# Sequence LSTM: zero matmuls in the last sixteen steps and behind the last logits, last sums spread as two rounded halves

## The diff under test

Three things. The zero matmuls (`fill`) also run in the last chunk, one more a step in place of the piece of input products that is missing there, and 18 more stand behind the last logits. The matmul that spreads `last` becomes two F32R matmuls, of the row's rounded upper half and of the rounded rest, which ScalarE and VectorE write from the transposed row; the selecting columns of the identity are copied once to an F32R tile, `pick`. VectorE computes `last` before the final sums of the last chunk and no longer behind them.

```diff
--- before.py
+++ after.py
@@ -1590,6 +1590,7 @@
 CHUNK = 16
 PIECE = 8
 FILLERS = 3
+TAIL_FILLERS = 18
 WIDE = (64, B, B, P)
 ORDER = (1, 0, 2, 3)
 LN_EVERY = 6
@@ -1626,7 +1627,8 @@
         l0, g = sb("l0", [P, CHUNK, B]), sb("g", [P, CHUNK, B])
         w, part, inc = (sb(n, [P, B, CHUNK]) for n in ("w", "part", "inc"))
         fw_half, diff_half, bw_half = (sb(n, [P, 1]) for n in ("fw_half", "diff_half", "bw_half"))
-        last, lastT = sb("last", [P, B]), sb("lastT", [B, D])
+        last, lastT = sb("last", [P, B]), Halves(ctx, nc, "l_lastT", [B, D])
+        pick = ctx.enter_context(nc.sbuf_tensor("l_pick", [B, B], F32R))
 
         const_set, started = sem("const_set"), sem("started")
         stats, moments, eps_added, rstd_ready = sem("stats"), sem("moments"), sem("eps_added"), sem("rstd")
@@ -1636,6 +1638,7 @@
         fc_done, c_done, h_done = sem("fc_done"), sem("c_done"), sem("h_done")
         logits_ready, l0_ready, sums = sem("logits_ready"), sem("l0_ready"), sem("sums")
         last_turned, lastT_ready = sem("last_turned"), sem("lastT_ready")
+        last_ready, lastT_high_set = sem("last_ready"), sem("lastT_high")
         out_ready, x_done, out_turned = sem("out_ready"), sem("x_done"), sem("out_turned")
 
         def out_unit(t):
@@ -1707,7 +1710,7 @@
                         ins = pe.transpose(bank[2 * k + 1][:, i * P:(i + 1) * P], z0[k][:, i, :], res["ident"][:, :])
                     ins.then_inc(z_turned, 1)
                 pe.wait_ge(started, 1)
-                pe.wait_ge(const_set, 6)
+                pe.wait_ge(const_set, 7)
                 for n in range(0, 16, 2):
                     piece(0, n)
                 pe.wait_ge(seq_ready, T)
@@ -1741,22 +1744,25 @@
                     if c and 1 <= s <= 4:
                         logits(c - 1, s - 1)
                         extra = 1
-                    if c + 1 < NCH:
-                        fill(c + 1, s, FILLERS - extra)
+                    fill(c + 1, s, FILLERS - extra + (c + 1 == NCH))
 
                 pe.wait_ge(seq_ready, T + UNITS + 1)
                 for n in range(4):
                     logits(NCH - 1, n)
-                pe.wait_ge(sums, SUMS * NCH + 1)
+                fill(NCH, 0, TAIL_FILLERS)
+                pe.wait_ge(last_ready, 1)
                 pe.transpose(TR[0:B, 0:P], last[:, :], res["ident"][:, :]).then_inc(last_turned, 1)
+                pe.wait_ge(sums, SUMS * NCH)
+                pe.wait_ge(lastT_high_set, 1)
                 pe.wait_ge(lastT_ready, 1)
                 for b in range(B):
                     if b >= 4:
                         pe.wait_ge(x_done, b - 3)
                     o = bank[b % 4]
-                    pe.matmul(o, res["ident"][0:B, b:b + 1].broadcast_to([B, P]),
-                              lastT[:, :].unsqueeze(1).broadcast_to([B, T, D]),
-                              start=True, stop=False, skip_group_check=True)
+                    for part in (lastT.high, lastT.low):
+                        pe.matmul(o, pick[:, b:b + 1].broadcast_to([B, P]),
+                                  part[:, :].unsqueeze(1).broadcast_to([B, T, D]),
+                                  start=(part is lastT.high), stop=False, skip_group_check=True)
                     pe.matmul(o[:, (T - 1) * P:], seq[:, (T - 1) * P + 1:N + 1, b], res["ident"][:, :],
                               start=False, stop=True, skip_group_check=True).then_inc(out_ready, 1)
 
@@ -1799,7 +1805,7 @@
                 a.activation(seq[:, N, :], hz[:, N % 2, P - B:P], ACT.Copy).then_inc(seq_ready, 1)
                 first_logit(NCH - 1)
                 a.wait_ge(last_turned, 1)
-                a.activation(lastT[:, :], TR[0:B, 0:P], ACT.Copy).then_inc(lastT_ready, 1)
+                a.activation(lastT.high[:, :], TR[0:B, 0:P], ACT.Copy).then_inc(lastT_high_set, 1)
 
             @block.vector
             def _(v):
@@ -1874,7 +1880,7 @@
                 v.memset(hz[:, :, :], 0.0).then_inc(h_done, 1)
                 v.memset(cell[:, :, :], 0.0)
                 v.memset(sig_i[:, :, :], 0.0).then_inc(c_done, 1)
-                v.wait_ge(const_set, 6)
+                v.wait_ge(const_set, 7)
                 v.tensor_tensor(b_sum[0:1, :], res["b_ih"][:, :], res["b_hh"][:, :], ALU.add).then_inc(started, 1)
                 v.memset(inc[:, :, :], 0.0)
                 v.tensor_tensor(diff_half[:, :], res["fw_att"][:, :], res["bw_att"][:, :], ALU.subtract)\
@@ -1911,10 +1917,15 @@
                     if c > 1 and s == 1:
                         sums_of(c - 2, 5)
                 sums_of(NCH - 2, 5)
-                for k in range(6):
+                for k in range(5):
                     sums_of(NCH - 1, k)
+                v.wait_ge(sums, SUMS * (NCH - 1) + 5)
                 v.tensor_scalar(last[:, :], inc[:, :, CHUNK - 1], bw_half[:, 0:1], None, ALU.mult)\
-                    .then_inc(sums, 1)
+                    .then_inc(last_ready, 1)
+                sums_of(NCH - 1, 5)
+                v.wait_ge(lastT_high_set, 1)
+                v.tensor_tensor(lastT.low[:, :], TR[0:B, 0:P], lastT.high[:, :], ALU.subtract)\
+                    .then_inc(lastT_ready, 1)
                 for b in range(B):
                     v.wait_ge(out_ready, b + 1)
                     v.scalar_tensor_tensor(out=X[:, b, :, :], in0=bank[b % 4].rearrange("p (t d) -> p t d", t=T),
@@ -1939,6 +1950,7 @@
                     rsqrt(k, ves[k], mvs[k], rstds[k], T)
                 g_.wait_ge(const_set, 4)
                 g_.memset(keep[:, :, 0:1], 0.0).then_inc(const_set, 1)
+                g_.tensor_copy(pick[:, :], res["ident"][0:B, 0:B]).then_inc(const_set, 1)
                 g_.tensor_copy(wrep[:, :, :], res["W_linT"][:, :].unsqueeze(2).broadcast_to([P, 2, P]))\
                     .then_inc(const_set, 1)
                 for u in range(UNITS):
```

## The computation

```python
def _lstm(x, W_ih, W_hh, b_ih, b_hh):
    x_proj = jnp.einsum('btd,gd->btg', x, W_ih) + b_ih + b_hh
    def step(carry, xp):
        h, c = carry
        gates = xp + h @ W_hh.T
        i, f, g, o = jnp.split(gates, 4, axis=-1)
        c = jax.nn.sigmoid(f) * c + jax.nn.sigmoid(i) * jnp.tanh(g)
        h = jax.nn.sigmoid(o) * jnp.tanh(c)
        return ((h, c), h)
    _, hs = jax.lax.scan(step, (h0, c0), jnp.swapaxes(x_proj, 0, 1))
    return jnp.swapaxes(hs, 0, 1)
lstm_out = _lstm(x, W_ih, W_hh, b_ih, b_hh)
logits = jnp.einsum('bth,lh->btl', lstm_out, W_lin) + b_lin
g = jax.lax.stop_gradient(jnp.argmax(logits, axis=-1).astype(lstm_out.dtype))[..., None]
w = g * lstm_out
inc = jnp.cumsum(w, axis=1)
prefix = inc - w
suffix = inc[:, -1:, :] - inc
return 2.0 * lstm_out + prefix * fw_att + suffix * bw_att
```

## Where the time went without the edit

| what | value |
|---|---|
| median of 3 runs | 4553.38 us (4551.76 to 4555.18) |
| the profiled execution | 4552.11 us, its span 4550.2 us |
| granted TensorE clock, mean of the span | 0.97 |
| TensorE busy in the span | 4196.1 us (92%) |
| VectorE busy in the span | 2355.1 us (52%) |
| ScalarE busy in the span | 1970.7 us (43%) |
| granted clock from 2530 to 2550 us | 1.00 |
| granted clock from 2575 to 2595 us | 0.50 |
| granted clock from 2700 to 2800 us | 1.00 |

### Its profile

The page is one execution under the profiler, slowest core; times in us unless marked ns, Lnnn a source line. Parts: engine busy times, 40 slices in busy tenths (PEclk is TensorE's granted clock), DMA queues, the critical chain, the costliest instruction groups (busy, mean ns, idle before and its releaser), DMA issues. The chain is left out here.

```text
span 4550.2 us, 82234 instructions
## 1 busy us (share of the span) xinstructions
PE 4196.1 (92%) x27879; PEld 3473.1 (76%) x27879; DVE 2355.1 (52%) x9019; ACT 1970.7 (43%) x6195; POOL 308.4 (7%) x513
## 2 busy tenths in 40 slices
PE   8899998878899999999999889998777699999999
PEld 5588885556668889999999756676444488888888
DVE  3355546867743334444444345555555555555555
ACT  1144443444422235555555435556566533333332
POOL 1000000011100000000000000000222100000000
PEclk9999999999999999999999779999899899999999
DMA  5000000000000000000000000000000000000000
GB/s 160 0 1 0 0 1 0 0 1 0 0 1 0 0 1 2 2 1 2 2 1 2 1 1 0 0 0 1 1 0 0 1 6 5 5 5 3 4 5 8
DMA packets 31663, 25.00 MB, mean 5 GB/s; under 512 B 4250, under 2 KB 28882, under 8 KB 30932
## 3 DMA queue, kind: packets, MB, share of 16 engines
q1 hardware_dynamic: 30052, 20.94, 1.5%
q10 hardware_dynamic: 1392, 1.38, 0.1%
HBM read 18.12 MB, written 4.19 MB: 5 GB/s over the span
## 5 line engine op out<-in xcount | busy, mean ns | idle before, releaser
L706 PEld LDWEIGHTS psum<-r_L_W,m_hF 128*128 128x128 f32 (+1 forms) x6144 | 762.9, 191 | 110.5 <-issue 46.6
L706 PE MATMUL psum<-r_L_W,m_hF 128*128 128x128 f32 (+1 forms) x6144 | 774.1, 276 | 12.3 <-ACT m_hF L767 12.3
L1684 PE MATMUL psum<-l_hz,r_W_hhT 128*128 128x16 f32 (+2 forms) x4096 | 585.6, 278 | 7.5 <-DVE l_hz L1899 7.4
L1684 PEld LDWEIGHTS psum<-l_hz,r_W_hhT 128*128 128x128 f32 x4096 | 525.9, 194 | 15.6 <-DVE l_hz L1899 12.1
L762 ACT ACTIVATE m_gate<-psum 128x512 f32<-128x512 f32 (+1 forms) x384 | 229.3, 597 | 619.8 <-PE psum L193 618.3
L865 DVE SCALAR_TENSOR_TENSOR m_acc<-psum,m_c,m_acc 128x128 f32<-128x128 f32 x1344 | 378.6, 345 | 176.3 <-PE psum L706 168.9
L193 PE MATMUL psum<-m_z_high,m_W_high 128*128 128x512 f32 (+1 forms) x1024 | 437.9, 428 | 30.0 <-DVE m_W_low L833 15.1
L811 DVE TENSOR_TENSOR m_hF<-psum,m_gate 128x512 f32<-128x512 f32 (+1 forms) x384 | 262.5, 689 | 388.4 <-ACT m_gate L762 385.0
L193 PE MATMUL psum<-m_z_high,m_W_low 128*128 128x512 f32 (+1 forms) x1024 | 405.6, 396 | 0.0
L193 PE MATMUL psum<-m_z_low,m_W_high 128*128 128x512 f32 (+1 forms) x1024 | 405.4, 396 | 0.0
L767 ACT ACTIVATE m_hF<-psum,r_L_b 128x512 f32<-128x512 f32 x384 | 252.2, 687 | 333.8 <-PE psum L193 213.7
(11 more groups left out here) (337 smaller groups left out, 7189.6 us busy)
## 6 DMA issues: line engine op xcount, KB each, us to landing
r_X<-in_x SPq DMA_DIRECT2D x16, 256.0 KB, 4.3
out_x<-r_X SPq DMA_DIRECT2D x16, 256.0 KB, 2.2
r_L_W<-in_L_w1T SPq DMA_DIRECT2D x1, 1364.0 KB
r_L_W<-in_L_w3T SPq DMA_DIRECT2D x1, 1364.0 KB
r_adj_t<-in_adj_t ACTq DMA_DIRECT2D x1, 1024.0 KB, 6.3
r_L_W<-in_L_w2T SPq DMA_DIRECT2D x8, 128.0 KB
r_WihT<-in_WihT SPq DMA_DIRECT2D x1, 1024.0 KB
r_WhhT<-in_WhhT SPq DMA_DIRECT2D x1, 1024.0 KB
```

The source lines that it names most:

```text
L706: ins = pe.matmul(Y[e % 2][:, t * P:(t + 1) * P], hF[e % 2 * C + j][0:size, t * P:(t + 1) * P], w["W2"][0:size, e, j, :], start=(j == 0), ...
L1684: return pe.matmul(gate(par, n, c0, c0 + wide), res["W_hhT"][:, ORDER[n] * D:(ORDER[n] + 1) * D], hz[:, t % 2, h0:h0 + wide], start=False, ...
```

## A guess before measuring

The kernel was taken as bound by the LSTM's step-to-step chain, then by TensorE alone. Savings of 10.9 + 28 + 1 = 40 us of 4553.4 gave 4513.5 us, range 4504 to 4525.

## Measured

Change in run time: -0.53%.

The changed kernel takes 4529.97 us (median of 5 runs, 4526.97 to 4530.64) against 4553.38 us before, also of 5 runs: 0.9947 of the time, 95% interval 0.9936 to 0.9957, 23.4 us faster. Forecast were 4513.5 us (range 4504 to 4525) and a saving of 40 us.

A forecast was written before the change was run, and what follows sets the result against it.

The forecast's parts named there:

- The last steps: Last sixteen LSTM steps: added zero matmuls replace the missing ones, the clock should stay at 2.4 GHz, about 10.9 us saved.
- Between the steps and the spread: Between the last LSTM step and the spread: logits and transpose run at the faster clock, about 1 us less.
- The spread: Sixteen rounds spreading the last sums after the LSTM: taken at 16 us, 28 us saved.
- The clock: In the spread: 16-partition matmuls may not hold the clock; 13 us warm, 24 us if it falls, 16 us taken.
- The size of a round: One spread round on TensorE: about 0.8 us warm, about 1.5 us if the clock falls again.
- The old round of 2.74 us: Spread before the change: 16 rounds, first matmul at 2607.7, last round's at 2649.7, 2.74 us a round.
- The rival that rounded matmuls with broadcast operands run at the full-precision rate: In the spread: 4.6 us a round, adds 30 us against 11 saved, 4572 us; slower given 0.02.

## Looking back

### Why the forecast of 40 us was too high

**The main cause.** Behind the last step, 16 rounds (one for each batch) spread the last sum over all tokens with matmuls; this is called the spread. Its rounds ran at 1.88 us and not at the 1 us that the forecast took for them, because its matmuls cover only 16 of 128 partitions. TensorE was busy all the time, but its granted clock fell to 0.50 about 1.5 us after the spread began and stayed there. With the operands widened to 128 partitions by rows of zeros, and nothing else changed, it stayed at 1.00, a round took 0.80 us, the spread 13.8 us and no longer 30.05, and the kernel 42.6 us less than before the change, not 23.4 (16.3 of these 19.2 us lie in the spread, the rest in stages that the edit doesn't touch). Widening them in the kernel before the change, without any of its edits, saved 22.1 us, as the clock then rose to 1.00 during the spread. With zero matmuls of 128 partitions added to each round it also stayed at 1.00, with the 16-partition operands left in place.

Widening also takes away short waits between the matmuls. That these, and not the partitions, let the clock fall was not tested by a run of its own. Rows of an earlier block speak against it: over 128 partitions, with pauses of 0.37 to 0.47 us between matmuls, the clock rose to 1.00 (at 1273 us of the kernel before), and behind three full-precision matmuls over 3 partitions without any pause it fell to 0.50 (at about 1321 us).

Of the 1.08 us between a round of 1.88 and one of 0.80, 0.63 are the clock (1.88 against 1.25 us with 16 partitions at either level) and 0.45 are weight loads; taken in the other order, 0.60 are the loads (1.88 against 1.28 us at the low clock) and 0.48 the clock. Behind a matmul over 16 partitions the load for the 128-partition transpose waits for about that matmul's end (0.65 us of idle loader a round at the low clock); behind one over 128 it runs beside it. Over the spread that is, by the first order and multiplied with 16, about 10 and 7 us (the first round ran at the full clock anyway).

**The last steps: right.** That the added zero matmuls hold the clock and save 10.9 us of the last steps held: from the first to the last, the 512 steps took 940.9 us and no longer 951.3, and with the zero matmuls taken out again they took 951.6.

**Between the steps and the spread: right.** About 1 us was forecast, 1.4 us measured, and the 18 zero matmuls (2592.0 to 2596.0 us) end just behind the write of the transpose's input (at 2595.8 us).

**The spread, forecast to save 28 us, measured at 14.5: here the prediction failed**, in two terms.

- The clock. The row of the kernel before that shows the spread with 43.49 of 44 us busy at a clock of 0.50 was read rightly, as a sign that matmuls over 16 partitions don't raise the clock, and that they may not hold it. But the sum then took 16 us for the spread, between 13 at the full clock (warm) and 24 at the low one (cold) and nearer to the warm case, not the cold case that the row spoke for. The same work, cold and fully busy for 44 us, had to be taken at its word.
- The size of a round. Cold it was put at 1.5 us and measured 1.88, warm at 0.8 and measured 1.25. The transpose was taken at about 0.3 us warm. The trace of the kernel before already showed it at 0.80 us cold, with 1.50 us of idle loader ahead of its weights:

```profile
2609.68 0.51 PEld L1760 LDWEIGHTS psum<-r_ident,l_seq 128*128 128x128 f32 x2 [1.50 <-issue]
2609.69 0.80 PE L1760 MATMUL psum<-r_ident,l_seq 128*128 128x128 f32 x2
```

  The forecast took the pace of rounded (F32R) matmuls, 0.23 us from one to the next, from an earlier block, where the operands cover 128 partitions; here the two were 0.30 us apart at the full clock and 0.59 at the low one. By the measured rounds the spread had to be put at 16 x 1.88 = 30 us.

The old round of 2.74 us that these terms start from is right (2607.68 to 2610.42 us), though the two starts given for it, 2607.7 and 2649.7, lie 42.0 us apart: the latter is that of the second instruction of the last round.

With 10.9 + 14.5 + 1 = 26.4 us for the sum, what remains to the measured 23.4 is drift of unchanged stages: 3.0 us in the traces. The start of the LSTM alone differs by up to 4.9 us among the kernels here; what causes this was not looked into.

**The rival that rounded matmuls with broadcast operands run at the full-precision rate fell.** Put back to full precision, with the zero matmuls kept, a round took 2.73 us against 1.88 with the rounded halves, and the kernel was only 11.0 us below the one before. With the halves but without the zero matmuls, the spread took 30.9 us against 44.5, all at the low clock: the halves save 13.6 us there.

The Trainium skill (TensorE: Matmul & The Clock Gate, Part 1) says that activity releases the throttle and tells it as how busy the engine has been. By busy time as the profile counts it, this case's rows differ: a stretch of 44 us with 43.49 busy stayed at 0.50 over 16 partitions, and a stretch as busy over 128 rose. The measurement decides here: what the profile calls busy isn't the activity that the clock follows.

The same page (Part 2, the step that loads the stationary operand) says that TensorE pulls a weight load ahead of matmuls in flight when the row groups don't conflict or the load goes to the background buffer, and that a load's time doesn't depend on the number of rows. The trace agrees with the second (0.18 us over 16 partitions, 0.19 over 128, at the full clock). For the first it shows that the load is pulled ahead from 128 to 128 partitions, and from 16 to 16 (the second half's weights load from 2597.13 us, beside the matmul of 2597.05), but not from 16 to 128; why it isn't was not tried.

### What to carry to other kernels

Where a stretch of fully busy TensorE shows a granted clock of 0.50 for long, look at how many partitions its matmuls cover before looking for pauses. Rows of zeros cost no columns: widening the operands to all 128 partitions kept or restored the clock and let the next weights load during the matmul. On top of the change this took 16 us off the spread, for two copies and wider tiles. And when a row says that the same kind of work stayed cold, price the cold case whole, round by round from the rows of that work and not from those of another block.

### What the runs showed of the hardware that was not expected

- Zero matmuls (stationary operand all zeros, 128 partitions) hold the clock at 1.00; matmuls over 16 partitions with real data, at full busy time, do not; nor did three full-precision matmuls over 3 partitions, 2.8 us without a pause, in an earlier block. With zero matmuls and 16-partition ones in turn (0.93 us of zeros in rounds of 2.17 us, one run) it held.
- A switch from a 16-partition matmul to a 128-partition weight load shows as idle loader time: 0.36 us a round at the full clock, 0.65 at the low one with rounded matmuls, and 1.50 with the full-precision ones, which took 2.07 us and not 0.79 and 0.63. Not all of that is lost: with 128 partitions on both sides, a rounded round is 0.45 us shorter at the full clock and 0.60 at the low one.
- At 0.80 us a round the widened spread is close to VectorE's addition of 0.69 us: little is left there for TensorE to give.
